# First layer's attention from single-pass float32r parts, with the output products inside the loop

## What was changed

Every product of the attention but the mask and the transposes is made of three float32r products of parts. The high part of q, k, v, the turned probabilities and the attention is written by ScalarE straight from PSUM, the rest by a VectorE subtraction. Two tiles are taken together for the values (256 columns, probabilities as moving operand) and for their output product, which now follows the values in the loop; VectorE multiplies it by the inverse row sums and adds it to x, so probabilities are no longer scaled and the attention isn't stored. The gate is multiplied into the output weights on GpSimd, and the biases of v and of the output go through 16 float32 products at the start. v is projected for two heads at once, 256 columns wide. Projection groups that fall into steps of short scores use the second bank of the odd score buffer. The loop is unrolled.

```diff
-            def scores(p, s):
-
-                b, i = (s // TILES) % 2, s % TILES
-                pe.wait_ge(exped, STEPS * p + s - 2 + 1 + CREDIT)
+            def scores(u):
+                h, i = u // TILES, u % TILES
+                b = h % 2
+                if u >= 2:
+                    pe.wait_ge(exped, u - 1)
...
                 n = causal_blocks(i) * P
-                for c in range(0, n, BANK):
-                    e = min(n, c + BANK)
-                    pe.matmul(S[s % 2][:, c:e], qt[b][:, i * P:i * P + P], kt[b][:, c:e], start=True, stop=(e < n))
+                for mq, mk in PASSES:
+                    for c in range(0, n, BANK):
+                        e = min(n, c + BANK)
+                        pe.matmul(S[u % 2][:, c:e], q[b][mq][:, i * P:i * P + P], k[b][mk][:, c:e],
+                                  start=(mq + mk == 0), stop=(mq == 1 and e < n))
...
+            def values(d, half):
+                h, a = d // PER, d % PER
...
+                for j in range((a + 1) * half, (a + 1) * (half + 1)):
+                    at = P if j == 2 * a + 1 else 0
+                    for mv, mp in PASSES:
+                        last = pe.matmul(V[:, at:], v[h % 3][mv][:, j, :], pt[d % 2][mp][:, j, at:],
+                                         start=(j + mv + mp == 0), stop=(mv == 1 and j == 2 * a + 1))
...
+            def out(u, d):
...
+                for j in range(2):
+                    for ma, mw in PASSES:
+                        last = pe.matmul(W[:, j * D:(j + 1) * D], att[d % 2][ma][:, j * P:j * P + P],
+                                         wo_part[h % 2][mw][:], start=(ma + mw == 0), stop=(ma == 1))
...
+            def constants(heads):
+                for h in heads:
+                    last = pe.matmul(ps[:, 1, 0:D], bias_v[:, h:h + 1].to_broadcast([P, P]), wo[:, h, :], start=(h == 0), stop=(h == HEADS - 1))
...
+            for u in range(STEPS + 3):
+                if u + 1 < STEPS:
+                    scores(u + 1)
...
+                if u < STEPS:
+                    turn(u)
+                if u >= 2 and u % 2 == 0 and u // 2 - 1 < DUOS:
+                    values(u // 2 - 1, 0)
+                if u >= 3 and u % 2 == 1 and (u - 3) // 2 < DUOS:
+                    values((u - 3) // 2, 1)
+                if u >= 4 and u % 2 == 0:
+                    out(u, (u - 4) // 2)
+                if u in group_at:
+                    group(u, group_at[u])
...
+            def keep_att(d):
+                act.wait_ge(valued, d + 1)
+                if d >= 2:
+                    act.wait_ge(outed, d - 1)
+                act.activation(att[d % 2][0][:], V, ACT.Copy).then_inc(att_high, 1)
...
-            def scale_rows(p, s):
-                n = causal_blocks(s % TILES) * P
...
-                dve.tensor_scalar(probs[:, s % 2, 0:n], probs[:, s % 2, 0:n], rinv[:, s % 2:s % 2 + 1], None,
-                                  ALU.mult).then_inc(normed, 1)
...
+                    dve.wait_ge(turned_high, at + 1)
+                    dve.tensor_tensor(pt[d % 2][1][:, 4 * c:4 * c + m, u % 2 * P:u % 2 * P + P],
+                                      T[at % 2][:, 0:m * P].rearrange("p (t d) -> p t d", t=m),
+                                      pt[d % 2][0][:, 4 * c:4 * c + m, u % 2 * P:u % 2 * P + P],
+                                      ALU.subtract).then_inc(turned_kept, 1)
...
+                    dve.scalar_tensor_tensor(out=x[:, i, :], in0=W[:, j * D:(j + 1) * D], scalar=rinv[:, i:i + 1],
+                                             in1=x[:, i, :], op0=ALU.mult, op1=ALU.add).then_inc(added, 1)
```

More of the change, by code:

```diff
@@ L86, in __init__ @@
         self.s_x = self.sem("s_x")
+        self.wo_in = self.sem("wo_in")
         self.norm_sems = {key: self.sem("norm_" + key) for key in
@@ L331, in attention_l0 @@
     HEADS, HD = 16, 128
-    PAIRS = HEADS // 2
-    STEPS = 2 * TILES
+    STEPS = HEADS * TILES
+    DUOS = STEPS // 2
+    PER = TILES // 2
     SCALE = float(np.float32(HD) ** np.float32(-0.5))
+    PASSES = ((0, 0), (0, 1), (1, 0))
     x, ht, ps = core.x, core.ht, core.ps
[L336 to L353, removed]
@@ L355, in attention_l0 @@
-    with ExitStack() as ctx:
[L357 to L361, removed]
+    chunks = [(causal_blocks(u % TILES) + 3) // 4 for u in range(STEPS)]
+    before = [sum(chunks[:u]) for u in range(STEPS + 1)]
@@ new lines, in attention_l0 @@
+    PLAN = {0: (0, "k1"), 1: (0, "q1"), 2: (0, "v2"), 3: (1, "k0"), 5: (1, "q0"), 7: (0, "v3"),
+            8: (1, "k1"), 9: (1, "q1"), 10: (2, "k0"), 11: (2, "q0"), 13: (2, "v0"), 15: (2, "v1")}
+    groups = [(0, "k0"), (0, "q0"), (0, "v0"), (0, "v1")]
+    group_at = {}
+    in_scores = []
+    w_uses = [(-1, "group", 0), (-1, "group", 2), (-1, "group", 3)]
+    for u in range(STEPS + 3):
+        if u >= 4 and u % 2 == 0:
+            w_uses.append((u, "out", (u - 4) // 2))
+        if u < STEPS and u % 16 in PLAN:
+            b, what = PLAN[u % 16]
+            if u // 16 * 2 + b < HEADS:
+                group_at[u] = len(groups)
+                if u % TILES < 3:
+                    in_scores.append(len(groups))
+                else:
+                    w_uses.append((u, "group", len(groups)))
+                groups.append((u // 16 * 2 + b, what))
@@ L371, in attention_l0 @@
[L371 to L376, removed]
+        rsum = core.sb("rsum", [P, TILES], F32, ctx)
+        rinv = core.sb("rinv", [P, TILES], F32, ctx)
+        bo = core.scb[:].rearrange("p k n -> p (k n)")
+        raw_in = [core.sem(f"raw_in{b}", ctx) for b in range(2)]
@@ new lines, in _ @@
+            sp.dma_start(bias_v[:], A["l0_bv"]).then_inc(bias_in, 16)
+            sp.dma_start(bo, A["l0_bo"].to_broadcast([P, D])).then_inc(bias_in, 16)
+            for p in range(HEADS // 2 - 1):
+                sp.wait_ge(qk_rest, 2 * p + 1)
+                sp.dma_start(raw[0][:], A["l0_wqk"][2 * p + 2]).then_inc(raw_in[0], 16)
+                sp.wait_ge(wv_rest, p + 1)
+                sp.dma_start(raw_v, A["l0_wv"][p + 1].rearrange("p (k n) -> p k n", k=KT)).then_inc(raw_v_in, 16)
+                sp.wait_ge(qk_rest, 2 * p + 2)
+                sp.dma_start(raw[1][:], A["l0_wqk"][2 * p + 3]).then_inc(raw_in[1], 16)
@@ L418, in _ @@
+            sp.wait_ge(wo_rest, HEADS)
             core.load_arena(sp, A, 0)
@@ L421, in _ @@
         def _(pe):
[L422 to L439, removed]
-                else:
[L441 to L445, removed]
-                last.then_inc(projected, 1)
@@ L459, in transposes, with bank_free @@
[L459 to L464, removed]
+            def bank_free(u, kind, n):
+                at = w_uses.index((u, kind, n))
+                if at > 0:
+                    _, last_kind, last = w_uses[at - 1]
+                    if last_kind == "group":
+                        pe.wait_ge(group_kept, last + 1)
+                    else:
+                        pe.wait_ge(added, 2 * last + 2)
@@ new lines, in group @@
+            def group(u, n):
+                h, what = groups[n]
+                c = int(what[1])
+                bank = group_bank(n)
+                if n in in_scores:
+                    if in_scores.index(n):
+                        pe.wait_ge(group_kept, in_scores[in_scores.index(n) - 1] + 1)
+                    if h:
+                        pe.wait_ge(exped, u - u % TILES)
+                elif n != 1:
+                    bank_free(u, "group", n)
+                if what[0] == "v":
+                    pe.wait_ge(wv_rest, h // 2 + 1)
+                    pe.wait_ge(h_rest, c // 2 + 1)
+                    for j in range(2):
+                        t = (2 * c + j) * P
+                        for mh, mw in PASSES:
+                            for kk in range(KT):
+                                last = pe.matmul(bank[:, j * 2 * HD:(j + 1) * 2 * HD], h_part[mh][:, kk, t:t + P],
+                                                 wv_part[mw][:, kk, :], start=(mh + mw + kk == 0),
+                                                 stop=(mh == 1 and kk == KT - 1))
+                else:
+                    pe.wait_ge(qk_rest, h + 1)
+                    pe.wait_ge(h_rest, c + 1)
+                    for mw, mh in PASSES:
+                        for kk in range(KT):
+                            last = pe.matmul(bank, qk_part[h % 2][mw][:, "qk".index(what[0]), kk, :],
+                                             h_part[mh][:, kk, c * BANK:c * BANK + BANK],
+                                             start=(mw + mh + kk == 0), stop=(mw == 1 and kk == KT - 1))
+                last.then_inc(projected, 1)
@@ L465, in transposes, with turn @@
+            def turn(u):
+                i = u % TILES
+                pe.wait_ge(exped, u + 1)
+                for c in range(chunks[u]):
+                    at = before[u] + c
+                    if at >= 2:
+                        pe.wait_ge(turned_kept, at - 1)
                     for j in range(4 * c, min(4 * c + 4, causal_blocks(i))):
```

(247 more changed lines are left out.)

292 lines of the change are left out of this document (123 added, 169 removed).

## What the kernel has to compute

```python
def _L0_attn_ref(query, w_q, b_q, w_k, b_k, w_v, b_v, w_o, b_o):
    q = (query @ w_q + b_q).reshape(B_, T_, NUM_HEADS, HEAD_SIZE)
    k = (query @ w_k + b_k).reshape(B_, T_, NUM_HEADS, HEAD_SIZE)
    v = (query @ w_v + b_v).reshape(B_, T_, NUM_HEADS, HEAD_SIZE)
    logits = jnp.einsum('bthd,bThd->bhtT', q, k) * jax.lax.rsqrt(jnp.float32(HEAD_SIZE))
    ...
    logits = logits - 10000000000.0 * (1.0 - mask)
    weights = jax.nn.softmax(logits, axis=-1)
    attn = jnp.einsum('bhtT,bThd->bthd', weights, v).reshape(B_, T_, NUM_HEADS * HEAD_SIZE)
    out = attn @ w_o + b_o
...
x = x + ga * _L0_attn_ref(h, ...)
```

## The kernel as it stood

| | before |
|---|---|
| median of 3 executions, us | 1716.09 |
| profiled execution, us | 1714.46 |
| its span, us | 1712.8 |
| TensorE busy, share of the span | 86% |
| VectorE busy | 60% |
| ScalarE busy | 31% |
| GpSimd busy | 13% |

### Profiler output for the unedited kernel

One profiled execution on the slowest core, in us unless ns is written; L12 is line 12 of the kernel. 1 busy time (PEld: TensorE's weight loads), 2 busy tenths in 40 slices (PEclk: granted clock), 3 DMA queues, 4 the chain that ended last, 5 costly groups with the idle time before them and its releaser, 6 DMA issues. The chain is left out here.

```text
span 1712.8 us, 23749 instructions
## 1 busy us (share of the span) xinstructions
PE 1466.1 (86%) x8010; PEld 1127.1 (66%) x8010; DVE 1026.5 (60%) x2226; ACT 537.6 (31%) x1220; POOL 221.1 (13%) x341
## 2 busy tenths in 40 slices
PE   6999999999999838608999999998989899898026
PEld 4788888888878726404777777776876566685014
DVE  3676666666672431164887878777243478542794
ACT  3333333333320102104444444434021355422401
POOL 1000000000000061362111211112000000000120
PEclk9999999999999775758999999999989999899557
DMA  4000000000000314502000000000210200000000
GB/s 176 13 19 9 9 18 9 18 9 18 0 19 2 145 35 143 199 14 71 22 7 1 28 1 22 0 1 1 93 56 0 83 1 1 13 1 25 0 0 25
DMA packets 17194, 56.10 MB, mean 33 GB/s; under 512 B 3946, under 2 KB 7866, under 8 KB 15968
## 3 DMA queue, kind: packets, MB, share of 16 engines
q1 hardware_dynamic: 10976, 47.96, 8.1%
q0 software_dynamic: 3840, 5.14, 0.9%
q10 hardware_dynamic: 2304, 2.10, 0.4%
HBM read 51.10 MB, written 9.44 MB: 35 GB/s over the span
## 5 line engine op out<-in xcount | busy, mean ns | idle before, releaser
L555 ACT ACTIVATE arena<-acc,nmax 128x128 f32<-128x128 f32 (+7 forms) x128 | 94.8, 741 | 280.0 <-DVE nmax L632 260.0
L477 PE MATMUL acc<-arena,v 128*128 128x128 f32 x1152 | 149.3, 275 | 0.0
L632 DVE TENSOR_REDUCE nmax<-acc 128x1 f32<-128x128 f32 (+7 forms) x128 | 96.8, 756 | 85.7 <-PE acc L456 84.0
L477 PEld LDWEIGHTS acc<-arena,v 128*128 128x128 f32 x1152 | 143.1, 192 | 5.0 <-issue 0.2
L455 PE MATMUL acc<-kt,arena 128*128 128x512 f32 (+3 forms) x384 | 145.2, 487 | 0.0
L180 ACT ACTIVATE ht<-acc,modc 128x128 f32<-128x128 f32 x128 | 49.5, 454 | 276.7 <-PE acc L170 276.2
L1422 PE MATMUL acc<-v,xn 128*128 128x256 f32 x576 | 135.3, 380 | 0.3 <-ACT o L1527 0.3
L1520 ACT ACTIVATE arena<-acc,nmax 128x256 f32<-128x256 f32 (+7 forms) x128 | 94.3, 739 | 109.0 <-DVE nmax L1639 108.5
L1422 PEld LDWEIGHTS acc<-v,xn 128*128 128x128 f32 x576 | 108.3, 190 | 15.8 <-ACT o L1527 0.5
L1392 PE MATMUL acc<-k,wmod 128*128 128x512 f32 (+3 forms) x288 | 109.9, 503 | 4.3 <-ACT arena L1520 2.4
L1639 DVE TENSOR_REDUCE nmax<-acc 128x1 f32<-128x256 f32 (+7 forms) x128 | 95.0, 755 | 29.4 <-PE acc L1393 23.2
(11 more groups left out here) (335 smaller groups left out, 2864.0 us busy)
## 6 DMA issues: line engine op xcount, KB each, us to landing
wexp<-in_l_wexp SPq DMA_DIRECT2D x16, 768.0 KB, 5.3
wmod<-in_wmod SPq DMA_DIRECT2D x4, 1536.0 KB, 7.6
early<-in_l_wqkv SPq DMA_DIRECT2D x14, 385.0 KB, 3.0
wo<-in_l_wo SPq DMA_DIRECT2D x2, 2048.0 KB, 7.9
arena<-in_arena SPq DMA_DIRECT2D x1, 3072.0 KB, 12.8
arena<-in_arena SPq DMA_DIRECT2D x1, 2310.0 KB, 8.6
slots_in<-zero SPq DMA_DIRECT2D x4, 512.0 KB, 13.3
rows<-slots_in ACTq DMA_DIRECT2D x16, 128.0 KB, 2.1
```

The lines of the kernel that those rows point to most:

```text
L477: last = pe.matmul(V[:, (i % 4) * P:(i % 4) * P + P], v[b][:, j, :], probs_t[:, s % 2, j, :], start=(j == 0), stop=(j == causal_blocks(i) ...
L555: act.activation(probs[:, s % 2, 0:n], S[s % 2][:, 0:n], ACT.Exp, bias=nmax[:, s % 2:s % 2 + 1], accum_out=rsum[:, s % 2:s % 2 + 1]).then_ ...
L632: dve.tensor_reduce(nmax[:, s % 2:s % 2 + 1], S[s % 2][:, 0:n], AX_X, ALU.max, negate=True).then_inc(maxed, 1)
```

## On the chip

The kernel now needs 2.4% less time.

The kernel is faster: 1673.42 us median (1670.13 to 1676.34) against 1714.12 us (1711.8 to 1716.45) for the kernel before; the ratio is 0.9762, 95% interval 0.9734 to 0.979. The profiled execution's span went from 1712.8 to 1669.7 us.

What follows compares the result with a forecast made beforehand. TensorE was taken to bound the kernel, busy 129.8 of 130 us. Its 41 us less work, against bias products, start, drain and waits, left about 22 us less: 1694 us, range 1650 to 1738.

Steps and rivals of the forecast that it cites:

- TensorE sets the pace before and after: Attention loop: TensorE bounds the kernel, busy 129.8 of 130 us at full clock, while VectorE has 86.1 and ScalarE 41.7.
- A 256-column float32r pass takes 0.125 us, a 128-column one 0.11: TensorE pass prices: 0.125 us for 256 columns, in no profile row and so assumed, and 0.11 for 128 columns.
- The strongest way to a slower kernel: Short float32r passes: fixed cost makes 256 columns 0.15 us, adding 50 us, ending near 1744; slower by over 0.3%: chance 0.25.
- That is 41 us less on TensorE: Attention products: values 128 to 120 us, output 56 to 48, v projection 57 to 48, scores 123 to 107, all on the path.
- Transposes, mask and the q and k groups stay: Other TensorE work in the attention: transposes, mask and the q and k projection groups were taken as unchanged.
- Against it, 19 us: bias products 7, start and drain 8 to 10, some waits: Added costs: 16 float32 bias products 7 us, start and drain together 8 to 10, waits in heavy steps a few us.
- VectorE 23 us a head and ScalarE 21, close enough for some waits: Loop: VectorE 23 us a head and ScalarE 21, against 29 to 30 for TensorE, with waits of a few us in all.

## Looking back

### Why the prediction was wrong

Forecast were 1694 us and about 22 us gained; measured were 1673.4 us and 40.7 us. The direction and the mechanism held, the gain was twice the forecast one. **The main cause of the gain is the work of TensorE**: it was busy for 129.8 of 130 us of the loop before and for 130.0 after, and with scores, values and output product put back into float32, everything else of the change kept, the attention ended 38.7 us later out of the 45.2 that it had gained, and the kernel took 1706.7 us. A float32 product is two instructions, called halves here; the change puts three float32r instructions, called passes, in its place.

- *TensorE sets the pace before and after.* Right. With a third of the values' passes left out a pair of heads fell by 3.29 us and the kernel by 27.
- *A 256-column float32r pass takes 0.125 us, a 128-column one 0.11.* A little high for the first, which measured 0.120 to 0.126 as the mean of a group and 0.120 between two passes inside one. The second measured 0.097 in the scores and about 0.11 in the values. The strongest way to a slower kernel, a pass of 256 columns at 0.15 us, did not come.
- *"That is 41 us less on TensorE."* This is the step that failed: the passes were priced too high, the values' above all. Measured by the length of a pair it is 60.5 us: the output stage of 56.5 us is gone, and the eight pairs, which now hold that work, are still 0.5 us shorter each, 4.0 in all. By the spacing of records the values give 16 to 19 us, where 8 were put, the scores 20 for 16, the output 10.5 for 8, v 10 to 11 for 9; transposes, mask, q and k together give 1 to 3 us, where nothing was put. The values' 960 passes were put at 120 us and took 109 to 113. The forecast's own prices give 117 (768 passes at 0.125 and 192 at 0.11), so 3 us were lost in the adding up.
- *Transposes, mask and the q and k groups stay.* Right within 3 us, though the plain spacing says otherwise (20.5 us a pair before, 19.1 after, 11.5 us for all pairs). Where a float32 record is followed by a float32r one, its spacing is 0.08 us short (0.028 for 0.109, transposes) and that of the next is as much too long (0.20 for 0.12). The kernel before has 8 such borders a pair, all in front of q and k groups; the kernel after has 16, all between transposes and values. So 5 us went out of the transposes' row and 5 out of that of q and k, into the values', without any change of work. The run with the values alone in float32 shows it: the transposes go back to 7.96 us a pair from 6.67, and the pair grows by only 1.47.
- *Against it, 19 us: bias products 7, start and drain 8 to 10, some waits.* Nearly right: 60.5 of work less and 44.9 of attention less leave 15.6 us. The bias products held TensorE for 7.3 us, 4.4 of them inside the loop; the start grew by only 1.0; what follows the last scores, output stage aside, grew by 7.9. The remaining 2.3 us lie in the loop; the last pair, which has no projections of a next one, has no gain of 1.7 us from them.
- *VectorE 23 us a head and ScalarE 21, close enough for some waits.* Too high: 91.4 and 79.6 us busy in 130 are 20.7 and 18.0 us a head of 29.4, and TensorE's records show no gap. That it shows none is owed to the second bank of the odd score buffer, which takes the projection groups that fall into steps of short scores: with all projection groups sent through the output's bank the kernel took 1712.5 us, and TensorE stood still for 8.6 of 130 us, waiting for VectorE's additions. The prediction passed over this part of the change.

### What to carry to other kernels

Where TensorE is busy without a gap, price a change by the length of one whole period of the loop, before and after. The spacing of one group is not its price where float32 and float32r instructions meet: the border between their records moved by 0.08 us behind transposes here and by 0.19 behind 256-column halves, and that alone made transposes, q and k look 10 us cheaper. Three float32r passes beat one float32 product at 256 and 512 columns and lose at 128 (0.29 us for 0.22), and the columns saved are not all time saved: for the values they came to a gain of only 1.47 us a pair of 15. And when new work is put into a full loop, look first for the PSUM bank that it will share; one shared bank cost here as much as the whole change brought.

### What the runs showed of the hardware

What a short pass costs beyond its columns can be read from the run with the values alone in float32. A pair of heads has 9216 columns of values. At full clock (2.4 GHz), at four cycles a column for float32 and one for each of three passes (the 0.86 and 0.227 us for 512 columns come near it), the passes should save 9216 / 2400 = 3.84 us a pair. They save 1.47. The missing 2.37 us over 120 passes are 20 ns each on the mean, an estimate from these numbers that takes the float32 halves to have no such cost. By width it is not one figure: 14 ns at 512 columns (0.227 for 512 / 2400), 13 at 256 (0.120), 44 at 128 (0.097), by the spacings of the kernel after.

The granted clock in the stages behind the attention differed between the kernels, with the same code there. In the 40 us that begin 80 us after the attention's end it was 0.52 in the kernel after and 0.74 with three products in float32:

```profile
607.05:647.05 40.00, 40.00 (x190) 33.83 (x190) 5.69 (x16) 8.66 (x24) 4.42 (x8) 0.52 0.54 180
```

```profile
645.73:685.73 40.00, 38.38 (x237) 31.91 (x236) 7.05 (x21) 12.05 (x34) 4.97 (x9) 0.74 0.66 225
```

In the second TensorE ran 237 matmuls in the time of 190, and the stages behind then took 1135.2 us for 1142.7. What moves the clock there is not shown. With all projection groups through one bank it was 0.75 in the same 40 us, and the stages behind took 1142.8 us all the same; in the kernel before, whose attention ended latest, it was 0.52, as with the values alone in float32. And ten executions of the kernel with three products in float32 had a mean granted clock of 0.902 to 0.917 and took 1701 to 1718 us. In the comparison of before and after the clock of that stretch is the same, and the stages behind differ by 2.1 us.
